# Retention kernel: VectorE's and ScalarE's work of a step in another order

## The chip, the cores and the metric

One NeuronCore of a Trainium2 chip runs the whole program. The metric is the device time of one execution in microseconds; the time before is the median of three runs. Engines are called TensorE (PE, with its weight loads PEld), VectorE (DVE), ScalarE (ACT), GpSimd (POOL) and SyncE (SP).

## The reference

The program is a small hybrid model on one sequence of 2048 tokens of width 128: four layers of retention with an MLP, a mixture of experts, an oscillator attention and the experts again. The change touches retention alone:

```python
for i in range(4):                                   # L = 4, D = 128, H = 8 heads of 16
    x  = layer_norm(X)
    Q, K, V = rotate(x @ Wq[i], cos, sin), rotate(x @ Wk[i], cos, -sin), x @ Wv[i]
    att = einsum('bnhd,bmhd->bhnm', Q, K) * Dm       # Dm: causal, decays by head
    Y  = einsum('bhnm,bmhd->bnhd', att, V)
    Y  = (Y - mean(Y)) * rsqrt(var(Y) + EPS)         # per head
    Yr = (swish(x @ Wg[i]) * (Y * gn_s[i] + gn_b[i])) @ Wo[i] + X
    X  = gelu(layer_norm(Yr) @ W1[i]) @ W2[i] + Yr
```

## The kernel before

Retention works on chunks of 128 tokens, two chunks to a group: 8 groups a layer, 32 groups over four layers. Inside a chunk the scores are masked and multiplied out; between chunks a state of decayed keys times values is handed on. The groups run through a software pipeline. Each engine walks the same loop of 39 steps t = 0 to 38 and does, in a step, its part of several groups of different age: `on(n)` is true where group t - n exists. So in step t the projections belong to group t, the rotation and the scores to t - 1, masks and outputs to t - 2, head variances to t - 3, normalised heads and the Wo projection to t - 5, the MLP to t - 6 and t - 7.

The order of the work is written out by hand: each engine has a function `step` that calls its parts one after another, and every engine executes its own queue strictly in that order. Semaphores join the engines; an instruction that waits holds up all that stands behind it on its engine. An older group's step can be done by one engine while another is already in the next.

In one step VectorE (`step` at L1006) takes row statistics (L861), adds the Wo projection to the residual (`projection_added`, L958), takes the head variances out of PSUM (L984), the MLP's row statistics (L977) and aggregates them (L869). Then comes one chain for the reciprocal roots of all variances of the step: L991 and the eight small instructions of `rsqrt_steps` (L159 to L182), each waiting for the one before. Behind it stand `means` (nmr, L905), the two products of the rotation (`cos_part` L840, `sin_part` L846, both out of PSUM), the key-value sums (`keys_values`, L808, out of PSUM), the two state updates (`new_state`, L815, all tensors in SBUF), the gate (L823, with PSUM), the two masks on half of the heads (`masked`, L795, out of PSUM), the normalised heads (ynT, L945, with PSUM), their gating (gyT, L913, all in SBUF) and the MLP's sum (L831, with PSUM).

GpSimd does three large things in a step, all in SBUF: the sum of the two rotation products (qk, L521), which waits for `sin_part`, and the two masks on the other half of the heads (att, L501), each of which waits for ScalarE's copy of these scores out of PSUM (`raw_scores`, L362, called by `first_raw` and `second_raw`).

ScalarE (`step` at L472) spreads the head scales (head_rs, L394, waits for the chain), copies values and the gate's tanh (`values_copied`, L415 and L416, waits for TensorE's projection of the step before), squares and copies the outputs (L448, L450), normalises four row blocks (xz, L370, waits for nmr), and copies raw scores (L362), transposed rows (`rows_copied`, xzT, L438), queries and keys (`qk_copied`, L431), the MLP's hidden rows (L459) and the queries by head (L468).

TensorE (`step` at L727) turns the scales (L646, waits for head_rs and yT), does the MLP's second product (L631), turns the rows (L659, waits for xz and the gate), the Wo projection (`project`, L614, waits for gyT), turns queries and keys (L669, waits for GpSimd's sum), reads the states (L585, waits for the first state update of the step), then the MLP's first product (L697), the projections (L708, L718, L720), keys by values (L683), head variances (L596), outputs (L570) and scores (L560).

Of the kernel before, what the change touches and what calls it, by code (L numbers as in the profile page):

```python
# [194 lines left out]
def retention(nc, a, xin, resid, out_stats, consts, small, banks, loaded_x, loaded_small, ffn_w, rows_in,  # L195
# [12 lines left out]
    with ctx:  # L208
# [100 lines left out]
        with nc.Block() as blk:  # L309
# [34 lines left out]
            def _(act):  # L344
# [33 lines left out]
                def tables_doubled(t, u, on):  # L378
                    first, last = DOUBLED_FIRST.get(t, (0, 0))
                    tables.doubled(act, first, last)  # L380
# [9 lines left out]
                def scales_spread(t, u, on):  # L390
                    if on(5):
                        wait(act, s["rs_ready"], t + 1)
                        wait(act, s["scale_ready"], t - 5)
                        act.activation(head_rs[:].rearrange("p c (a d) -> p (c a) d", d=DH),  # L394
                                       spread(rs[:, 6:22].unsqueeze(2), 2, DH), ACT.Copy) \
                           .then_inc(s["rs_spread"], 1)
# [9 lines left out]
                def values_copied(t, u, on):  # L406
                    if on(1):
                        g, v = t - 1, (u - 1) % RING
                        wait(act, s["vg_ready"], g + 1)
                        wait(act, s["y_ready"], 2 * g - 6)  # L410
                        wait(act, s["gate_ready"], g - 3)
                        for c in range(2):
                            src = b_xv[:, c * P:c * P + P].rearrange("p (q j d) -> p q j d", q=4, j=2)
                            dst = ve[:, v, c].rearrange("p q e j d -> p q (e j) d")[:, :, 0:4:3, :]
                            act.activation(dst, src, ACT.Copy)  # L415
                        act.activation(th[:, v], b_xv[:, 256:512], ACT.Tanh, scale=0.5).then_inc(s["v_sb"], 1)  # L416
# [5 lines left out]
                def second_raw(t, u, on):  # L422
                    if on(2):
                        raw_scores(t - 2, 1)

                def qk_copied(t, u, on):
                    if on(1):
                        g, v = t - 1, (u - 1) % RING
                        wait(act, s["qkt_ready"], g + 1)
                        wait(act, s["y_ready"], 2 * g - 6)  # L430
                        act.activation(qkT[:, v].rearrange("p a b c -> p (a b c)"), b_wq, ACT.Copy) \  # L431
                           .then_inc(s["qkT_sb"], 1)

                def rows_copied(t, u, on):
                    lo, hi = (0 if on(0) else 2), (4 if on(6) else 2)
                    if hi > lo:
                        wait(act, s["xzt_ready"], t + 1)
                        act.activation(xzT[:, lo:hi].rearrange("p a b -> p (a b)"),  # L438
                                       b_xv[:, lo * P:hi * P], ACT.Identity,
                                       scale=lnsb[:, 0:1], bias=lnsb[:, 1:2]).then_inc(s["xzT_sb"], 1)  # L440
# [30 lines left out]

                def step(t, u, on):  # L472
                    tables_doubled(t, u, on)
                    scales_spread(t, u, on)
                    values_copied(t, u, on)
                    outputs_copied(t, u, on)
                    rows(t, u, on)
                    input_rows(t, u, on)
                    mlp_rows(t, u, on)
                    first_raw(t, u, on)  # L480
                    rows_copied(t, u, on)
                    qk_copied(t, u, on)
                    second_raw(t, u, on)
                    mlp_hidden(t, u, on)
                    queries_by_head(t, u, on)

# [61 lines left out]
            def _(pe):  # L548
# [27 lines left out]
                def states(t, u, on):  # L576
                    if on(2):
                        g, v = t - 2, (u - 2) % RING
                        if on(5):
                            wait(pe, s["yn_ready"], t - 4)  # L580
                        else:
                            wait(pe, s["yT_sb"], g)
                        wait(pe, s["state_ready"], 2 * g + 1)
                        for c in range(2):
                            pe.matmul(b_y[:, c * P:c * P + P], state[:, c], qkT[:, v, 0, c], start=(c == 0),  # L585
                                      stop=False, skip_group_check=True).then_inc(s["state_read"], 1)

                def head_variances(t, u, on):
                    if on(3):
                        g = t - 3  # L590
                        if not on(1):
                            wait(pe, s["var_taken"], t - 3)
                        wait(pe, s["yT_sb"], g + 1)
                        for c in range(2):
                            for q in range(4):
                                ins = pe.matmul(head_var[32 * q:32 * q + 32, c * HEADS:c * HEADS + HEADS],  # L596
                                                sqT[:, c, 32 * q:32 * q + 32], block[:, 0:P:DH],
                                                start=True, stop=True)
                        ins.then_inc(s["var_ready"], 1)
# [62 lines left out]
                def qk_turned(t, u, on):  # L662
                    if on(1):
                        g, v = t - 1, (u - 1) % RING
                        if on(7):
                            wait(pe, s["x_next"], t - 6)
                        wait(pe, s["rot_sum"], g + 1)
                        for n in range(4):
                            ins = pe.transpose(b_wq[:, n * P:n * P + P], qk[:, v, n % 2, n // 2], eye)  # L669
                        ins.then_inc(s["qkt_ready"], 1)  # L670
# [56 lines left out]
                def step(t, u, on):  # L727
                    if t == 4:
                        pe.wait_ge(s["loaded_w"], 16 * N_W)
                    scales_turned(t, u, on)  # L730
                    mlp_down(t, u, on)
                    rows_turned(t, u, on)
                    project(t, u, on)
                    qk_turned(t, u, on)
                    states(t, u, on)
                    mlp_up(t, u, on)
                    queries_keys(t, u, on)
                    values_gate(t, u, on)
                    keys_by_values(t, u, on)
                    head_variances(t, u, on)  # L740
                    both_outputs(t, u, on)
                    both_scores(t, u, on)

# [4 lines left out]
            def _(dve):  # L748
# [126 lines left out]
                def first_keys_values(t, u, on):  # L875
                    if on(2):
                        wait(dve, s["var_ready"], t - 3)
                        keys_values(t - 2, 0)
# [55 lines left out]
                def sin_part(t, u, on):  # L934
                    if on(1):
                        rotate_sin(t - 1)
# [14 lines left out]
                        masked(t - 2, 0)  # L951

                def projection_added(t, u, on):
                    if on(6):
                        g = t - 6
                        x2 = pair(resid, g)
                        wait(dve, s["wo_ready"], g + 1)
                        dve.tensor_tensor(x2, b_og[:, 0:256].rearrange("p (c d) -> p c d", c=2), x2,  # L958
                                          ALU.add).then_inc(s["yr_ready"], 1)
# [45 lines left out]

                def step(t, u, on):  # L1006
                    row_statistics(t, u, on)
                    projection_added(t, u, on)
                    variances_taken(t, u, on)
                    mlp_statistics(t, u, on)  # L1010
                    aggregated(t, u, on)
                    newton = chain_begun(t, on)
                    block_joined(t, u, on)
                    chain_ended(t, newton)
                    means(t, u, on)
                    values_centred(t, u, on)
                    cos_part(t, u, on)
                    sin_part(t, u, on)
                    first_keys_values(t, u, on)
                    second_state(t, u, on)  # L1020
                    first_state(t, u, on)
                    gated_values(t, u, on)
                    second_keys_values(t, u, on)
                    first_scores_masked(t, u, on)
                    heads_normalised(t, u, on)
                    gated(t, u, on)
                    mlp_joined(t, u, on)
                    second_scores_masked(t, u, on)

                run(step)(dve)  # L1030
# [1245 lines left out]
```

## Time and profile before

| what | value |
|---|---|
| median of 3 runs | 663.48 us (660.34 to 666.81) |
| the profiled execution's own time | 663.22 us |
| its span, first to last instruction | 661.4 us |
| mean granted TensorE clock | 0.950 of full speed |
| busy, share of the span: TensorE / VectorE / ScalarE / GpSimd | 81 / 85 / 53 / 32% |

Retention fills the first 402 us or so; behind it come experts, oscillator and experts. A row of an engine in order of time gives start, duration, engine, line, operation, output and inputs; instructions of one line that follow each other are merged into one row with their count (x2), and the time from the first start to the last end. Successive instructions of an engine can overlap by some hundredths of a microsecond, so a start-to-start distance is a little less than a duration. Brackets name idle time before an instruction and what ended it.

### The profile page before, as it was taken

To read this page: it belongs to the slowest core of one execution; us is meant where nothing else is said; L and a number is where in the kernel's file an instruction comes from. 1 tells how busy PE (TensorE), PEld (TensorE's weight loads), DVE (VectorE), ACT (ScalarE), POOL (GpSimd) and SP (SyncE) were. 2 spreads that over 40 slices of the span, in tenths; PEclk is the share of its full clock that TensorE was granted. 3 is DMA by queue.
4 is the path that set the end of the run, shared out by engine and by line. 5 is a ranking of instruction groups with operands and counts; after the bars stand their busy time and mean duration, and the time that the engine had idled before them with its cause. 6 is when DMAs were issued, how large, how long until landed. Compare 5 with 4: busy or idle time off the path is not lost. (4 is left out here: it accounts for less than half of the span.)

```text
span 661.4 us, 15683 instructions
## 1 busy us (share of the span) xinstructions
PE 535.9 (81%) x5236; PEld 416.6 (63%) x5236; DVE 562.5 (85%) x1816; ACT 348.9 (53%) x799; POOL 214.6 (32%) x225
## 2 busy tenths in 40 slices
PE   1767787878787878787878679979939999997994
PEld 1555666666666666666666555669715577655993
DVE  6799999999999999999999667968896899995563
ACT  2655666666665666665665445938633431021770
POOL 2343333333333333333333300717610000045462
PEclk9877899998999998999999889989969999999898
DMA  9959999990000000000000003123120000001325
GB/s 319 375 103 172 173 167 172 166 143 3 1 2 2 2 1 2 1 2 2 2 1 2 1 0 105 52 64 89 49 64 0 0 2 0 1 24 54 89 66 148
DMA packets 61136, 43.41 MB, mean 66 GB/s; under 512 B 4640, under 2 KB 58272, under 8 KB 60800
## 3 DMA queue, kind: packets, MB, share of 16 engines
q1 hardware_dynamic: 56160, 35.42, 27.5%
q0 software_dynamic: 2496, 5.13, 2.3%
q10 hardware_dynamic: 2400, 1.84, 0.9%
q8 instruction: 43, 0.70, 0.5%
q14 instruction: 37, 0.30, 0.2%
HBM read 18.38 MB, written 24.01 MB: 64 GB/s over the span
## 5 line engine op out<-in xcount | busy, mean ns | idle before, releaser
L501 POOL TENSOR_TENSOR att<-att,small 128x512 f32<-128x512 f32 x64 | 81.6, 1275 | 122.6 <-ACT att L362 122.6
L521 POOL TENSOR_TENSOR qk<-cosq,sinq 128x512 f32<-128x512 f32 x32 | 40.6, 1269 | 115.9 <-DVE sinq L846 115.9
L1185 POOL DMA_INDIRECT rows_back<-ffn_yt,ffn_front x46 | 48.4, 1051 | 39.9 <-DVE ffn_yt L1536 34.4
L370 ACT ACTIVATE xz<-resid,nmr,rs 128x128 f32<-128x128 f32 x128 | 53.6, 504 | 7.0 <-DVE nmr L905 7.0
L1365 PE MATMUL banks<-ffn_xtT,ffn_wt 128*128 128x128 f32 x368 | 51.7, 286 | 2.2 <-DVE ffn_hr L1530 2.1
L815 DVE SCALAR_TENSOR_TENSOR state<-kv_sum,small 128x128 f32<-128x128 f32 x64 | 53.1, 867 | 0.0
L614 PE MATMUL banks<-wo,gyT 128*128 128x128 f32 x128 | 22.3, 298 | 35.4 <-DVE gyT L913 35.4
L659 PE MATMUL banks<-small,xz 128*128 128x128 f32 x128 | 22.6, 292 | 33.9 <-DVE gate L823 16.7
L1365 PEld LDWEIGHTS banks<-ffn_xtT,ffn_wt 128*128 128x128 f32 x368 | 47.4, 201 | 2.7 <-ACT ffn_wt L1212 2.3
L431 ACT ACTIVATE qkT<-banks 128x512 f32<-128x512 f32 x32 | 19.1, 598 | 48.3 <-PE banks L669 48.3
L614 PEld LDWEIGHTS banks<-wo,gyT 128*128 128x128 f32 x128 | 17.3, 196 | 41.2 <-issue 41.2
L1037 PE MATMUL banks<-small 128*128 128x512 f32 (+1 forms) x74 | 32.5, 559 | 13.1 <-POOL osc_taps L1608 11.5
L795 DVE TENSOR_TENSOR att<-banks,small 128x512 f32<-128x512 f32 x64 | 43.1, 677 | 0.0
L438 ACT ACTIVATE xzT<-banks,lnsb 128x512 f32<-128x512 f32 (+1 forms) x38 | 27.0, 710 | 30.5 <-PE banks L659 30.4
L1176 POOL DMA_INDIRECT rows_in<-ffn_front,ffn_slot x32 | 32.0, 1000 | 29.0 <-DVE ffn_slot L1448 20.5
L659 PEld LDWEIGHTS banks<-small,xz 128*128 128x128 f32 x128 | 14.1, 145 | 42.0 <-DVE gate L823 24.5
L708 PE MATMUL banks<-wqkvg,xzT 128*128 128x256 f32 x128 | 37.9, 423 | 3.2 <-ACT qkT L431 2.5
L697 PE MATMUL banks<-xzT,w 128*128 128x256 f32 x128 | 38.3, 428 | 0.2 <-ACT xzT L438 0.2
L362 ACT ACTIVATE att<-banks 128x512 f32<-128x512 f32 x64 | 38.2, 596 | 0.0
L1168 POOL MEMSET ffn_all_one<- 128x8 f32 x2 | 0.2, 106 | 115.8 <-POOLq L1600 83.6
L631 PE MATMUL banks<-w,hT 128*128 128x128 f32 x256 | 36.8, 283 | 0.5 <-ACT hT L459 0.5
L560 PE MATMUL banks<-qexp,qkT 32*128 32x256 f32 x512 | 36.7, 400 | 0.0
(260 smaller groups left out, 1503.0 us busy)
## 6 DMA issues: line engine op xcount, KB each, us to landing
rows_in<-zero_rows SPq DMA_DIRECT2D x16, 1032.0 KB, 20.3
shared_tab<-in_rot SPq DMA_DIRECT2D x3, 1024.0 KB, 12.2
routed_sb<-in_routed SPq DMA_DIRECT2D x1, 3072.0 KB, 12.0
ffn_front<-rows_in SPq DMA_DIRECT2D x46, 64.5 KB, 1.9
ffn_yg<-rows_back SPq DMA_DIRECT2D x8, 256.0 KB, 3.7
shared_tab<-in_rot ACTq DMA_DIRECT2D x1, 1024.0 KB, 10.0
w<-in_W SPq DMA_DIRECT2D x2, 512.0 KB, 7.6
times<-in_times SPq DMA_DIRECT2D x1, 1024.0 KB, 4.9
```

Source lines behind the costliest of these rows:

```text
L362: act.activation(att[:, c, HALF:HEADS].rearrange("p (r e) n -> p r e n", e=PER_TILE), b_att[:, 2:4, c], ACT.Copy).then_inc(s["att_raw"], 1)
L370: ins = act.activation(xz[:, n], resid[:, (g % GROUPS) * 2 + n % 2], ACT.Identity, scale=rs[:, n:n + 1], bias=nmr[:, n:n + 1])
L501: pool.tensor_tensor(att[:, c, HALF:HEADS], att[:, c, HALF:HEADS], spread(causal.unsqueeze(1), 1, HALF), ALU.mult) \
L521: pool.tensor_tensor(qk[:, v].rearrange("p a b c -> p (a b c)"), cosq[:].rearrange("p a b -> p (a b)"), sinq[:].rearrange("p a b -> p (a b ...
L614: ins = pe.matmul(b_og[:, c * P:c * P + P], gyT[:, c], wo[:, layer(g), :], start=True, stop=True)
L631: ins = pe.matmul(b_wq[:, c * P:c * P + P], hT[:, f, c * P:c * P + P], w2[:, layer(g), f, :], start=(f == 0), stop=(f == 1 and g < STEPS - ...
L697: ins = pe.matmul(b_xv[:, 256 * f:256 * f + 256], w1[:, layer(g), f * P:f * P + P], xzT[:, 2:4], start=True, stop=True)
L708: ins = pe.matmul(b_wq[:, 256 * c:256 * c + 256], xzT[:, c], wqkvg[:, layer(t), 0:2, :], start=True, stop=True)
L795: dve.tensor_tensor(att[:, c, 0:HALF].rearrange("p (r e) n -> p r e n", e=PER_TILE), b_att[:, 0:2, c], spread(spread(causal.unsqueeze(1).u ...
L815: dve.scalar_tensor_tensor(out=state[:, 1 - c].rearrange("p (q n) -> p q n", q=4), in0=spread(kv_sum[:, c].unsqueeze(1), 1, 4), scalar=chu ...
L1185: pool.indirect_dma_start(rows_back, bass.IndirectOffsetOnAxis(ap=token, axis=0), yt[:, j % RING], None).then_inc(stored[j % RING], 16)
L1365: ins = pe.matmul(banks[:, 2 + v, n * P:n * P + P], wt[:, j % WT_RING, n * P:n * P + P], xtT[:, v], start=True, stop=True)
```

## The change

The instructions stay what they are. On VectorE `projection_added` moves from the start of a step to its end, and by one step, to group t - 5; `mlp_statistics` moves ahead of `variances_taken`; `means` stands behind `cos_part`; the second state update of the older group stands directly behind `sin_part`, the first one behind the normalised heads; the first mask moves towards the end. On ScalarE `values_copied` moves to the front and `second_raw` ahead of `qk_copied`. On TensorE `mlp_up` moves ahead of `states`, and `head_variances` ahead of `keys_by_values`, with the wait that the latter has had.

```diff
@@ -471,16 +471,16 @@
 
                 def step(t, u, on):
                     tables_doubled(t, u, on)
+                    values_copied(t, u, on)
                     scales_spread(t, u, on)
-                    values_copied(t, u, on)
                     outputs_copied(t, u, on)
                     rows(t, u, on)
                     input_rows(t, u, on)
                     mlp_rows(t, u, on)
                     first_raw(t, u, on)
                     rows_copied(t, u, on)
+                    second_raw(t, u, on)
                     qk_copied(t, u, on)
-                    second_raw(t, u, on)
                     mlp_hidden(t, u, on)
                     queries_by_head(t, u, on)
 
@@ -588,7 +588,9 @@
                 def head_variances(t, u, on):
                     if on(3):
                         g = t - 3
-                        if not on(1):
+                        if t < 4:
+                            wait(pe, s["kv_taken"], 2 * (t - 1))
+                        else:
                             wait(pe, s["var_taken"], t - 3)
                         wait(pe, s["yT_sb"], g + 1)
                         for c in range(2):
@@ -732,12 +734,12 @@
                     rows_turned(t, u, on)
                     project(t, u, on)
                     qk_turned(t, u, on)
+                    mlp_up(t, u, on)
                     states(t, u, on)
-                    mlp_up(t, u, on)
                     queries_keys(t, u, on)
                     values_gate(t, u, on)
+                    head_variances(t, u, on)
                     keys_by_values(t, u, on)
-                    head_variances(t, u, on)
                     both_outputs(t, u, on)
                     both_scores(t, u, on)
 
@@ -951,8 +953,8 @@
                         masked(t - 2, 0)
 
                 def projection_added(t, u, on):
-                    if on(6):
-                        g = t - 6
+                    if on(5):
+                        g = t - 5
                         x2 = pair(resid, g)
                         wait(dve, s["wo_ready"], g + 1)
                         dve.tensor_tensor(x2, b_og[:, 0:256].rearrange("p (c d) -> p c d", c=2), x2,
@@ -1005,26 +1007,26 @@
 
                 def step(t, u, on):
                     row_statistics(t, u, on)
-                    projection_added(t, u, on)
+                    mlp_statistics(t, u, on)
                     variances_taken(t, u, on)
-                    mlp_statistics(t, u, on)
                     aggregated(t, u, on)
                     newton = chain_begun(t, on)
                     block_joined(t, u, on)
                     chain_ended(t, newton)
+                    cos_part(t, u, on)
                     means(t, u, on)
                     values_centred(t, u, on)
-                    cos_part(t, u, on)
                     sin_part(t, u, on)
+                    second_state(t, u, on)
                     first_keys_values(t, u, on)
-                    second_state(t, u, on)
-                    first_state(t, u, on)
                     gated_values(t, u, on)
                     second_keys_values(t, u, on)
-                    first_scores_masked(t, u, on)
                     heads_normalised(t, u, on)
+                    first_state(t, u, on)
                     gated(t, u, on)
                     mlp_joined(t, u, on)
+                    first_scores_masked(t, u, on)
+                    projection_added(t, u, on)
                     second_scores_masked(t, u, on)
 
                 run(step)(dve)
```

## Rows read from the trace of the kernel before

**Rows 1.** Busy time by stretch: from:to, length, each engine's busy us, clock, DMA.

```profile
0.00:83.20 83.20, 52.67 (x593) 41.34 (x594) 71.55 (x253) 44.09 (x109) 27.35 (x29) 0.88 1.02 228
83.20:346.50 263.30, 216.12 (x2883) 172.81 (x2883) 251.93 (x764) 164.61 (x408) 91.27 (x72) 0.97 0.29 42
```

Columns behind the length: PE, PEld, DVE, ACT and POOL busy us (instructions), granted TensorE clock, DMA share, GB/s.

**Rows 2.** The same view for two steps, in which a spell of lower clock falls.

```profile
203.83:214.62 10.79, 8.69 (x117) 6.99 (x116) 10.32 (x32) 6.71 (x17) 3.66 (x3) 0.91 0.01 2
214.62:226.40 11.78, 10.20 (x125) 8.22 (x124) 11.30 (x33) 7.17 (x18) 3.95 (x4) 0.93 0.01 1
```

**Rows 3.** VectorE's groups, 83.2 to 346.5 us: count, busy us, mean ns, idle before.

```profile
L815 DVE SCALAR_TENSOR_TENSOR state<-kv_sum,small 128x128 f32<-128x128 f32 x48 | 40.5, 882 | 0.0
...
L991 DVE TENSOR_SCALAR vv<-mv 128x6 f32<-128x6 f32 x24 | 24.8, 1032 | 0.8
```

**Rows 4.** VectorE in order of time, one typical step (start us, us, instruction).

```profile
203.83 1.15 DVE L991 TENSOR_SCALAR vv<-mv 128x6 f32<-128x6 f32 x1
...
206.58 0.18 DVE L182 SCALAR_TENSOR_TENSOR rs<-vt,vy 128x22 f32<-128x22 f32 x1
...
208.08 0.24 DVE L808 SCALAR_TENSOR_TENSOR kv_sum<-kv_sum,small,banks 128x32 f32<-128x32 f32 x1
208.24 1.69 DVE L815 SCALAR_TENSOR_TENSOR state<-kv_sum,small 128x128 f32<-128x128 f32 x2
...
209.58 0.34 DVE L815 SCALAR_TENSOR_TENSOR state<-kv_sum,small 128x128 f32<-128x128 f32 x1
...
210.34 0.68 DVE L795 TENSOR_TENSOR att<-banks,small 128x512 f32<-128x512 f32 x1
...
211.44 0.56 DVE L913 SCALAR_TENSOR_TENSOR gyT<-ynT,gn,gate 128x256 f32<-128x256 f32 x1
211.93 0.41 DVE L831 TENSOR_TENSOR resid<-banks,resid 128x256 f32<-128x256 f32 x1
```

The row at 209.58 is the second of the two instructions at 208.24, asked for alone.

**Rows 5.** GpSimd in order of time, three stretches: one step, 222 us, 362 us.

```profile
203.68 1.27 POOL L501 TENSOR_TENSOR att<-att,small 128x512 f32<-128x512 f32 x1 [2.75 <-ACT att L362]
208.24 1.27 POOL L521 TENSOR_TENSOR qk<-cosq,sinq 128x512 f32<-128x512 f32 x1 [3.30 <-DVE sinq L846]
210.45 1.27 POOL L501 TENSOR_TENSOR att<-att,small 128x512 f32<-128x512 f32 x1 [0.94 <-ACT att L362]
...
222.23 1.26 POOL L501 TENSOR_TENSOR att<-att,small 128x512 f32<-128x512 f32 x1 [1.86 <-ACT att L362]
...
362.53 1.48 POOL L501 TENSOR_TENSOR att<-att,small 128x512 f32<-128x512 f32 x1 [3.88 <-ACT att L362]
```

**Rows 6.** VectorE in order of time at these last two places.

```profile
222.31 1.47 DVE L913 SCALAR_TENSOR_TENSOR gyT<-ynT,gn,gate 128x256 f32<-128x256 f32 x1
...
362.38 0.48 DVE L913 SCALAR_TENSOR_TENSOR gyT<-ynT,gn,gate 128x256 f32<-128x256 f32 x1
```

**Rows 7.** ScalarE in order of time, the step of rows 4.

```profile
207.12 0.43 ACT L415 ACTIVATE ve<-banks 128x128 f32<-128x128 f32 x2
...
207.70 0.40 ACT L448 ACTIVATE sqT<-banks 128x256 f32<-128x256 f32 x1
...
208.23 1.66 ACT L370 ACTIVATE xz<-resid,nmr,rs 128x128 f32<-128x128 f32 x4
209.76 0.61 ACT L362 ACTIVATE att<-banks 128x512 f32<-128x512 f32 x1
211.01 0.78 ACT L438 ACTIVATE xzT<-banks,lnsb 128x512 f32<-128x512 f32 x1 [0.63 <-PE banks L659]
```

**Rows 8.** TensorE in order of time, a step with a stretch without waits.

```profile
216.95 0.69 PE L718 MATMUL banks<-wqkvg,xzT 128*128 128x128 f32 x4
...
221.82 0.63 PE L659 MATMUL banks<-small,xz 128*128 128x128 f32 x4
223.92 0.68 PE L614 MATMUL banks<-wo,gyT 128*128 128x128 f32 x4 [1.47 <-DVE gyT L913]
...
227.10 0.71 PE L718 MATMUL banks<-wqkvg,xzT 128*128 128x128 f32 x4
```

## The prediction

> **What bounds the kernel now.** I read the stretches first, then VectorE's groups, then one step of each engine in order of time, and last two places that show who waits for whom at GpSimd.
>
> By stretch, retention's even part is 83.2 to 346.5 us: 24 steps (the count of L991 [rows 3]) in 263.30 us. VectorE is busy for 251.93 us of it, TensorE for 216.12, ScalarE for 164.61, GpSimd for 91.27, and DMA hardly matters [rows 1]. A typical step takes 10.79 us, with VectorE busy 10.32 and TensorE 8.69. TensorE's clock falls to its lower level, 1.2 GHz, for a spell now and then; a step behind such a fall takes 11.78 [rows 2]. VectorE's idle time is small gaps inside its dependent chain, so **VectorE's own queue sets the step**, and TensorE has about 2 us to spare.
>
> Not all of that VectorE time is work. The group of state updates has a mean of 0.882 us, and the first instruction of the reciprocal-root chain (L991, 6 columns wide) one of 1.032 us [rows 3]. In order of time, the second state update of a step takes 0.34 us where the pair takes 1.69. L991 takes 1.15 us where another link of its chain takes 0.18 [rows 4]. GpSimd explains both [rows 5]. Its sum for the rotation runs from 208.24 to 209.51, and the first state update starts beside it and gets free at its end. Its second mask runs from 203.68 to 204.95, and L991 ends at 204.98. A mask that reads PSUM took its usual 0.68 us at 210.34, beside GpSimd's first mask. So some VectorE instructions whose tensors all lie in SBUF wait for a whole GpSimd instruction. The reader is to see a time that belongs to neither engine's work: per typical step 2 x (0.882 - 0.34) = 1.08 us at the state and 1.15 - 0.18 = 0.97 at the chain. A third, 0.56 - 0.48 = 0.08, falls on gyT [rows 4, 6]. In another step gyT takes 1.47 us, because a mask began at 222.23 and it at 222.31 [rows 5, 6].
>
> **The change, part by part.** No instruction is added or removed, and no DMA is issued or moved; the four lists of a step are reordered on VectorE, ScalarE and TensorE. Times below are moved onto the step of [rows 4], whose last chain link starts at 206.58.
>
> *State update beside the rotation's sum.* After the change the second state update of an older group follows the sine product at once, where the key-value sum stands now: 208.08. GpSimd's sum starts at 208.24 [rows 4, 5]. The update is therefore 0.16 us ahead. Whether that is enough is shown at 362.38: gyT began 0.15 us before a mask, took its bare 0.48 us, and the mask took 1.48 instead of 1.27 [rows 5, 6]. I charge GpSimd 0.1 us for a 0.34 us update. The delayed sum ends near 209.6 and only feeds TensorE's transposes, which wait later for other work anyway, so that costs nothing. The Trainium skill, "SBUF — State Buffer", section "Who interferes with whom", says that issue order decides who blocks, and that the loser of the shared pair is held for a whole instruction; the trace agrees at 222.31, where 0.08 us of lateness cost 0.99 us.
>
> Behind it come a key-value sum, the gate, the other sum and ynT, and then the other state update. From the second state update to gyT, 209.58 to 211.44, the trace has an update, the gate, a sum, a mask and ynT in 1.86 us; less the mask's 0.60, and with a second sum of 0.16 (208.08 to 208.24), that is 1.42 us from one update to the other. So the other update comes at 209.5, or 209.4, since ynT's result is no longer awaited at once. GpSimd's sum is then 0.1 to 0.2 us from its end, and as an update that stood beside a sum ended only 0.15 us behind it, the stall is near nothing. I book the full 1.08 as gained and keep 0.1 for the range.
>
> *The chain beside the second mask.* On ScalarE the second raw copy moves ahead of qk_copied, directly behind rows_copied (L438), so the second mask starts sooner. The xz rows also come sooner: values_copied, 0.58 us from 207.12 to 207.70, stands today between the chain's end and xz, and afterwards ahead of both, where ScalarE idles now [rows 7]. With xz at 207.65 its four instructions end at 209.31, the transposes of about 0.7 us follow, L438 starts near 210.1, the raw copy near 210.8 and the mask 0.69 us later: 211.5 to 212.8. On VectorE the masks of PSUM and projection_added now fill this time, and L991 of the next step comes, if a step is the 8.66 us found below and the rest of the chain takes 206.58 - 204.98 + 0.18 = 1.78, at 206.58 + 8.66 - 1.78 = 213.5. The gain is the full 0.97, with 0.7 us to spare.
>
> *gyT beside the first mask.* gyT now starts behind that state update: 209.4 + 0.27, near 209.7. The first mask starts 2.22 us after xz (208.23 to 210.45), so at 209.87 [rows 5, 7]. gyT is ahead by 0.1 to 0.2 us; gain 0.08.
>
> *projection_added one step earlier.* It now ends a step, so the statistics no longer read a sum just made. Its new wait is for the project matmuls: gyT ends at 210.2, four matmuls of 0.68 us [rows 8] end at 210.9, and VectorE comes to it behind gyT, the joined MLP and a mask, at 209.7 + 0.40 + 0.33 + 0.60 = 211.0 (successive starts come about 0.08 sooner than durations). No wait, but only 0.1 us lies between; behind it stand the second mask and the next step's chain.
>
> *means behind cos.* nmr comes one product later, 0.6 us if that is like a mask of the same width, at about 207.5; ScalarE's xz could not start before 207.65. Nothing.
>
> *TensorE's order.* mlp_up ahead of states, and head_variances ahead of keys_by_values: same matmuls. The new wait for var_taken falls on VectorE's variances of the next step, near 212.9, before TensorE comes to it. Nothing.
>
> **The new floor.** VectorE's step becomes 10.79 - 1.08 - 0.97 - 0.08 = 8.66. TensorE without waits: from L718 at 216.95 to L659 at 221.82 it ran on, 4.87 us; L659 itself 0.53 to the next start; from L614 at 223.92 to the next L718 3.18 us. Sum 8.58 [rows 8]. Two engines are then full at nearly the same length, so I take 8.66.
>
> 24 steps x (10.79 - 8.66) = 51.1 us. A spell at the lower clock adds 11.78 - 10.79 = 0.99 us today, because TensorE catches up. It loses about 10.79 x 0.09 + 11.78 x 0.07 = 1.8 us of matmul time [rows 2], and without spare time all of it shows. The stretch holds (263.3 - 24 x 10.79) / 0.99, about 4, of them: 4 x 0.8 = 3.3 us given back. Some six further steps outside the stretch have most stages running, at 2.1 us of the same stalls each; in the first 83 us the clock is 0.88 and TensorE nearer to its limit [rows 1], so I credit half, 6 us. The drain behind 346.5 is set by waits between engines that stay.
>
> Sum: 51.1 - 3.3 + 6 = 54. The profiled execution took 663.2 us in all (span 661.4), 0.3 below the median; 663.2 - 54 = 609. Predicted: **609 us**.
>
> **Bounds.** Low: TensorE's 8.58 holds about 0.1 us of gaps before L659, so 8.45 per step, all 12 us outside credited and no loss to the clock: 24 x 2.34 + 12 = 68, time 595. High: a whole stall of about 1 us survives in every step (rivals), 631; with the 0.1 us at the state, 634.
>
> **Rivals.**
>
> *gyT loses to the first mask.* The lead is 0.1 to 0.2 us on sums of ten numbers. If TensorE is late with the turned scales, ynT, the state update and gyT shift, and the mask need not. Then gyT waits up to 1.0 us, as at 222.31 [rows 6], project, projection_added and the next chain follow, and the step is 9.66: 24 x 1.13 + 6 - 1 = 32, time 631. Against it: the turned scales would have to be over 0.7 us late, and most of what delays them delays the mask as well. By the rule of the Trainium skill's "SBUF — State Buffer", section "Who interferes with whom", a flipped order costs up to the whole mask, which is this rival.
>
> *The second mask still meets the chain.* It needs 0.7 us of lateness on ScalarE that the chain does not share; then 0.97 comes back: 9.63, about 631. VectorE can't reach the chain before project, which stands behind the transposes that release L438 too, and this ties the two.
>
> *The change does not separate them.* GpSimd's work starts from sin and from ScalarE, both moved, so all three meetings could come back in other places: 10.8 per step, about 660, no change.
>
> *Slower: TensorE's clock.* With TensorE full, the step is 8.58 over the granted clock. At 0.88, as in the first stretch [rows 1], that is 9.75 and the time 663 - 24 x 1.04 - 6 = 632; at 0.79 it is today's step; at 0.75 it is 11.4 and the time 663 + 24 x 0.65 = 679. It decides below 0.79. For it: spells come in steps in which TensorE is busy for 81 and 87% of the time, too [rows 2]. Against it: with them the even stretch still has 0.97 as a mean.
>
> **Chances.** Forecast (steps of 8.4 to 8.9) 0.62; gyT 0.16; chain 0.08; clock between 0.79 and 0.9 0.05; no separation 0.04; slower 0.05. The first four end at or below about 634, so the range 595 to 634 leaves out little more than 1 in 10. A run can tell about 1% from no change: faster 0.90, same 0.04, slower 0.06.
>
> **What would show it.** Right: state updates at about 0.36 us in the mean, L991 near 0.2, gyT near 0.5; a step of about 8.7 us; TensorE's waits for gyT nearly gone and its busy share near its limit; spells at the lower clock costing 1.5 us and more. GpSimd's sum a little above 1.27. Wrong: any of these three VectorE groups still above 0.8, a wait of VectorE at projection_added for L614, or a granted clock below 0.9 in the even stretch.

## The result and the profile after

The changed kernel took 614.94 us as the median of four runs (611.82 to 619.65), the kernel before 663.06 us beside it: a ratio of 0.928 (0.920 to 0.935). The forecast was 609 us. Here and below medians are over all runs, and ratios leave out runs of a kernel that lie more than 1.5% above its fastest. The profiled execution of the changed kernel took 614.01 us with a span of 612.2, against 663.22 and 661.4 before, so 49.2 us are to be accounted for. Lines of the changed kernel behind 591 stand two higher than before (L817 is the state update, L915 gyT, L993 the first link of the chain, L947 ynT).

Busy time by stretch, the changed kernel (columns as in [rows 1]); the stretches are cut at the starts of the chain in steps 8, 15 and 32:

```profile
0.00:78.49 78.49, 50.10 (x591) 38.84 (x592) 61.38 (x253) 44.47 (x109) 28.70 (x29) 0.96 1.03 228
78.49:152.63 74.14, 64.65 (x847) 52.15 (x846) 57.27 (x224) 48.46 (x121) 27.04 (x21) 0.95 1.17 158
152.63:298.68 146.05, 143.99 (x2043) 119.03 (x2042) 137.92 (x540) 115.69 (x289) 65.26 (x51) 1.00 0.01 3
```

One typical step of it, in the same view (answers to [rows 2]):

```profile
204.40:213.00 8.60, 8.47 (x122) 7.00 (x121) 8.14 (x32) 6.83 (x18) 3.86 (x3) 1.00 0.01 2
```

A step takes 8.60 us instead of 10.79. VectorE's busy time fell from 10.32 to 8.14 us, TensorE's only from 8.69 to 8.47, and TensorE now fills 98% of the step. But the 24 steps 8 to 31 are two stretches. The last 17 took 146.05 us, 8.59 each. The first seven took 74.14 us, 10.6 each, with DMA engines full and TensorE busy for 87% of the time. That is 13.9 us above seven quiet steps, and they gained almost nothing on 7 x 10.79 = 75.5 us.

VectorE's groups over these 24 steps (answers to [rows 3]; count, busy us, mean ns, idle before):

```profile
L817 DVE SCALAR_TENSOR_TENSOR state<-kv_sum,small 128x128 f32<-128x128 f32 x48 | 16.5, 344 | 0.0
L947 DVE SCALAR_TENSOR_TENSOR ynT<-banks,gn,yT 128x256 f32<-128x256 f32 x24 | 11.6, 485 | 8.2 <-PE banks L648 7.2
L915 DVE SCALAR_TENSOR_TENSOR gyT<-ynT,gn,gate 128x256 f32<-128x256 f32 x24 | 11.5, 480 | 0.0
L993 DVE TENSOR_SCALAR vv<-mv 128x6 f32<-128x6 f32 x25 | 4.5, 182 | 0.9
```

All three stalls are gone: 0.344 us where 0.882 stood, 0.182 where 1.032 stood, and gyT at its bare 0.48, where the 24 steps before had 0.739 in the mean. GpSimd and VectorE in order of time, one step (answers to [rows 5] and [rows 4]):

```profile
207.85 1.31 POOL L521 TENSOR_TENSOR qk<-cosq,sinq 128x512 f32<-128x512 f32 x1 [3.53 <-DVE sinq L848]
210.06 1.27 POOL L501 TENSOR_TENSOR att<-att,small 128x512 f32<-128x512 f32 x1 [0.90 <-ACT att L362]
211.65 1.27 POOL L501 TENSOR_TENSOR att<-att,small 128x512 f32<-128x512 f32 x1 [0.32 <-ACT att L362]
```

```profile
206.19 0.18 DVE L182 SCALAR_TENSOR_TENSOR rs<-vt,vy 128x22 f32<-128x22 f32 x1
...
207.68 0.34 DVE L817 SCALAR_TENSOR_TENSOR state<-kv_sum,small 128x128 f32<-128x128 f32 x1
...
209.12 0.34 DVE L817 SCALAR_TENSOR_TENSOR state<-kv_sum,small 128x128 f32<-128x128 f32 x1
209.38 0.48 DVE L915 SCALAR_TENSOR_TENSOR gyT<-ynT,gn,gate 128x256 f32<-128x256 f32 x1
...
213.00 0.17 DVE L993 TENSOR_SCALAR vv<-mv 128x6 f32<-128x6 f32 x1
```

The state update at 207.68 is 0.17 us ahead of GpSimd's sum, which takes 1.31 us instead of 1.27. The other one starts 0.04 us before that sum ends and does not grow. gyT is 0.68 us ahead of the first mask. The chain begins at 213.00, 0.08 us behind the end of the second mask at 212.92.

TensorE in order of time, in the first of the two stretches:

```profile
110.74 0.68 PE L585 MATMUL banks<-qkT,state 128*128 128x128 f32 x4 [3.36 <-issue]
111.26 1.15 PE L710 MATMUL banks<-wqkvg,xzT 128*128 128x256 f32 x4
112.20 1.06 PE L720 MATMUL banks<-wqkvg,xzT 128*128 128x128 f32 x4
```

Here TensorE stood for 3.36 us although nothing that the profile shows held it ("issue"). There are two more such waits in this stretch, of 2.00 and 2.59 us, 7.95 us in all, and none behind it. After this one its clock falls: L720 takes 1.06 us here and 0.61 in a quiet step.

### The profile page after: what moved, and what is told of

It reads as the page before. It is cut to its first block and busy times, and to the rows that moved or that the text cites. A ratio compares the mean times of both kernels' runs of the same rounds, so it can differ in the third digit from the quotient of the medians.

```text
span 612.2 us, 15715 instructions
## 1 busy us (share of the span) xinstructions
PE 525.4 (86%) x5236; PEld 413.0 (67%) x5236; DVE 493.7 (81%) x1816; ACT 348.6 (57%) x799; POOL 214.6 (35%) x225
## 5 line engine op out<-in xcount | busy, mean ns | idle before, releaser
L521 POOL TENSOR_TENSOR qk<-cosq,sinq 128x512 f32<-128x512 f32 x32 | 41.9, 1308 | 135.5 <-DVE sinq L848 135.5
L1187 POOL DMA_INDIRECT rows_back<-ffn_yt,ffn_front x46 | 47.1, 1023 | 41.3 <-DVE ffn_yt L1538 40.1
L699 PE MATMUL banks<-xzT,w 128*128 128x256 f32 x128 | 36.6, 408 | 2.7 <-issue 2.4
L415 ACT ACTIVATE ve<-banks 128x128 f32<-128x128 f32 x64 | 14.3, 274 | 40.0 <-PE banks L722 40.0
L1214 ACT ACTIVATE ffn_wt<-routed_sb 128x512 f32 x46 | 28.9, 629 | 11.4 <-PE banks L1376 8.6
L570 PE MATMUL banks<-att,ve 128*32 128x128 f32 x1024 | 35.0, 277 | 0.0
L633 PEld LDWEIGHTS banks<-w,hT 128*128 128x128 f32 x256 | 33.5, 199 | 1.5 <-ACT hT L459 1.3
```

The costliest lines, as they stand in the source:

```text
L521: pool.tensor_tensor(qk[:, v].rearrange("p a b c -> p (a b c)"), cosq[:].rearrange("p a b -> p (a b)"), sinq[:].rearrange("p a b -> p (a b ...
L633: ins = pe.matmul(b_wq[:, c * P:c * P + P], hT[:, f, c * P:c * P + P], w2[:, layer(g), f, :], start=(f == 0), stop=(f == 1 and g < STEPS - ...
L1187: pool.indirect_dma_start(rows_back, bass.IndirectOffsetOnAxis(ap=token, axis=0), yt[:, j % RING], None).then_inc(stored[j % RING], 16)
```

## The experiments

Each theory below speaks of the same two disputes: whether VectorE's gain is the separation from GpSimd, and what the early steps lack. Ratios are to the kernel before, run beside each.

**Only the state updates moved.**

```diff
-                    first_keys_values(t, u, on)
                     second_state(t, u, on)
-                    first_state(t, u, on)
+                    first_keys_values(t, u, on)
...
                     heads_normalised(t, u, on)
+                    first_state(t, u, on)
```

> The kernel before with the two state updates alone moved: the older one directly behind sin, the other behind the normalised heads. Theory (a VectorE instruction that stands beside a GpSimd instruction waits for its end, and the order decides): the state group falls from 0.88 to about 0.35 us, 1.08 us a step; but gyT then comes at about 210.6 on the scale of the step of before, just behind the start of the first mask at 210.45, and takes about 1.4 us instead of 0.56; the chain still meets the second mask. The step stays near 10.6 us and the time near 657. Rival (the state updates were simply long work, or the gain comes with their place in the dependences): the step falls by the whole 1.1 us to 9.7, time about 634, gyT unchanged.

Measured: 625.72 us, ratio 0.942 (0.938 to 0.946). VectorE's groups, 150 to 290 us of this run:

```profile
L991 DVE TENSOR_SCALAR vv<-mv 128x6 f32<-128x6 f32 x15 | 17.1, 1143 | 0.5
L815 DVE SCALAR_TENSOR_TENSOR state<-kv_sum,small 128x128 f32<-128x128 f32 x28 | 9.6, 342 | 0.0
L913 DVE SCALAR_TENSOR_TENSOR gyT<-ynT,gn,gate 128x256 f32<-128x256 f32 x15 | 7.2, 478 | 0.0
```

The state falls and the chain keeps its stall, as the lock on GpSimd's instruction says, but my sum for gyT was wrong. With both updates gone from the middle of the step, gyT comes earlier by more than I had counted: it starts at 206.72 and the mask at 206.93, and the mask waits instead (1.41 us). So the whole gain stays: the step is 9.51 us, 1.28 less: 1.08 at the state, 0.08 at gyT, and 0.1 since ynT's result is no longer awaited at once (the next instruction starts 0.39 us behind ynT instead of 0.50). The 657 us expected for the time missed by as much. This run alone does not separate the theories, as the rival expected much the same time; the next two do.

**Only ScalarE's order changed.**

```diff
-                    scales_spread(t, u, on)
                     values_copied(t, u, on)
+                    scales_spread(t, u, on)
...
-                    qk_copied(t, u, on)
                     second_raw(t, u, on)
+                    qk_copied(t, u, on)
```

> The kernel before with ScalarE's two moves alone: values_copied ahead of the scale spread, the second raw copy ahead of the query-key copy. VectorE's and TensorE's queues are those of before. Theory: the second mask starts about 0.6 us sooner and ends before the chain begins; L991 falls from 1.15 to about 0.2 us, the state updates stay at 0.88 in the mean; step about 9.8 us, time about 637. Rival (VectorE's order alone matters, ScalarE has spare time anyway): step 10.8, no change.

Measured: 639.38 us, ratio 0.964 (0.959 to 0.969), step 10.18 us. VectorE's groups, 150 to 290 us:

```profile
L815 DVE SCALAR_TENSOR_TENSOR state<-kv_sum,small 128x128 f32<-128x128 f32 x28 | 23.6, 882 | 0.0
L913 DVE SCALAR_TENSOR_TENSOR gyT<-ynT,gn,gate 128x256 f32<-128x256 f32 x13 | 12.0, 921 | 0.5
L991 DVE TENSOR_SCALAR vv<-mv 128x6 f32<-128x6 f32 x14 | 2.4, 172 | 0.5
```

VectorE's list of instructions is the old one, and its chain is free of its stall all the same, since GpSimd's second mask comes sooner. A part is given back at a new place: gyT now waits 0.44 us for the first mask. 10.79 - 0.97 + 0.92 - 0.56 = 10.18. This is the gyT rival of the prediction, at work in a kernel that has only half of the change. The time came near the 637 us expected although the step missed its 9.8; the next run shows what made up for it.

**GpSimd's masks half as wide, in the kernel before.** Two of the four heads that GpSimd masks in a chunk are left unmasked.

```diff
-                    pool.tensor_tensor(att[:, c, HALF:HEADS], att[:, c, HALF:HEADS],
-                                       spread(causal.unsqueeze(1), 1, HALF), ALU.mult) \
+                    pool.tensor_tensor(att[:, c, HALF:HALF + 2], att[:, c, HALF:HALF + 2],
+                                       spread(causal.unsqueeze(1), 1, 2), ALU.mult) \
```

> The kernel before, with GpSimd masking two of its four heads of a chunk (the other two are left unmasked), so that its two masks are half as wide; the order of all engines is that of before. Theory (VectorE waits until the GpSimd instruction ends): the masks take about 0.65 us instead of 1.27, L991 about 0.5 instead of 1.15, the state updates stay at 0.88 since the rotation's sum is unchanged; step about 10.1 us, time 645 to 650. Rival (VectorE's long instructions have another cause): nothing changes but GpSimd's time.

Measured: 638.28 us, ratio 0.962 (0.957 to 0.966), step 10.17 us. VectorE and GpSimd, 150 to 290 us:

```profile
L815 DVE SCALAR_TENSOR_TENSOR state<-kv_sum,small 128x128 f32<-128x128 f32 x28 | 23.6, 883 | 0.0
L991 DVE TENSOR_SCALAR vv<-mv 128x6 f32<-128x6 f32 x13 | 7.8, 600 | 0.4
...
L501 POOL TENSOR_TENSOR att<-att,small 128x256 f32<-128x256 f32 x27 | 19.7, 729 | 54.9 <-ACT att L362 54.9
```

The order is untouched; GpSimd's mask lost 0.54 us (1.269 to 0.729), and L991 lost 0.55 (1.15 to 0.60). The state, beside the sum that kept its width, did not move. That shows the cause: VectorE's instruction is held for as long as GpSimd's lasts. The time fell by more than the 645 to 650 us expected. Of the 25.7 us that the span is shorter, 24 steps at 0.62 give 14.9; the spells of lower clock, gone from these steps, some 4.7; and the first eight steps 5.7. ScalarE's order had the same surplus: 24 steps in 243.9 us instead of 263.3, and 7.2 us outside them.

**The projection's sum put back.** In the changed kernel, `projection_added` stands again at the start of a step, for group t - 6:

```diff
-                    if on(5):
-                        g = t - 5
+                    if on(6):
+                        g = t - 6
...
                     row_statistics(t, u, on)
+                    projection_added(t, u, on)
+                    variances_taken(t, u, on)
                     mlp_statistics(t, u, on)
-                    variances_taken(t, u, on)
...
-                    projection_added(t, u, on)
```

> The changed kernel with projection_added back at the start of a step, for group t - 6, and the statistics of the MLP behind the variances as before; all else as changed. Theory (the gain is the separation from GpSimd's work, and the new step of 8.60 us is TensorE's): no stall returns or a small one, since VectorE comes to the chain at nearly the same time; within 1% of 615. Rival (the earlier sum is what shortens the loop over the MLP): the step grows by 0.4 us or more, time 625 and above.

Measured: 610.81 us, ratio 0.920 (0.915 to 0.926), quiet steps of 8.60 us. No loss, so the earlier sum is not where the gain comes from.

**VectorE's chain shortened in the changed kernel.** The last four instructions of the reciprocal root are left out in retention, so that its result is a rough and wrongly scaled root:

```diff
-                    chain = RS_LINKS + 1
+                    chain = 4
...
-                    return rsqrt_steps(dve, vv[:], vy[:], vt[:], s["rs_chain"], chain * t + 1,
+                    return rsqrt_short(dve, vv[:], vy[:], vt[:], s["rs_chain"], chain * t + 1,
```

> The changed kernel with the second half of the reciprocal root left out of retention's chain (its result is then a rough and wrongly scaled root): 0.86 us less VectorE work in each step, nothing else moved. Theory (TensorE sets the new step): in the quiet stretch from 150 us the step stays at 8.5 to 8.6 us, VectorE waits for TensorE instead; time 612 to 616. Rival (VectorE still sets it): the step falls to about 7.8 us and the time to about 595.

Measured: 603.88 us, with runs from 590.4 to 613.53, too far apart for a ratio. The quiet steps tell it: 8.60 us, as before the cut. VectorE's group of ynT, 160 to 286 us:

```profile
L963 DVE SCALAR_TENSOR_TENSOR ynT<-banks,gn,yT 128x256 f32<-128x256 f32 x15 | 7.3, 485 | 13.5 <-PE banks L664 13.5
```

The 0.86 us taken off VectorE turned into 0.9 us of waiting for TensorE's turned scales in each step. TensorE sets the new step. In its profile the gain over the changed kernel lies in the first eight steps (70.9 us against 78.5) and in the last seven (39.9 against 46.8), which suggests that the chain is on the path there; steps 8 to 31 took 224.0 us instead of 220.2.

**The zero rows' writes.** SyncE writes 18 transfers of zero rows for the experts, one behind the other; their packets run from about 40 to 156 us. Six kernels put them elsewhere: as one block from step 16 or from step 8, spread over the steps from step 3 (also in the kernel before), and spread from step 8 (also with the projection's sum put back). Each has one wait more in SyncE's list, as here for the block behind step 16 (9 in place of 17 for step 8; the paced ones have the wait before each of 16 transfers, with 4 + 2k for step 3, or 9 + 3k // 2 for step 8):

```diff
                 sp.wait_ge(s["zeroed"], 5)
+                sp.wait_ge(s["rs_ready"], 17)
                 for rows in rows_in:
```

> The changed kernel with the writes of the zero rows (18 transfers, about 143 us of the DMA engines) held back until VectorE has ended the chain of step 16; nothing else moved. Theory (in the changed kernel TensorE is short of instructions while these writes fill the DMA engines, since its instructions come by the same DMA engines): the steps before 150 us fall from about 10 to 8.6 us, and about 14 steps behind it grow from 8.60 to about 10 instead; TensorE's waits with no releaser move there; time about 615. Rival (the early steps are slow for the falls of TensorE's clock, or for something in the first layers): the early steps stay as they are, the later ones stay at 8.60.

> The changed kernel with the same writes spread over the steps: one transfer of 1 MB every second step, from step 3 to 34. Theory: the DMA engines are busy about half of the time, TensorE's instructions come in time more often, and the early steps fall to 8.6 to 9.3 us without a slow stretch later: 604 to 612. Rival: any DMA beside TensorE costs the same in proportion to its bytes, so the loss is only spread: about 615.

> The kernel before with the same pacing of the zero rows' writes. Both theories: no change within 1% (660 to 667), since VectorE sets the step of 10.79 us there and TensorE's missing instructions hide in its 2 us of spare time. If it is faster by more than 1%, the writes cost the kernel before something as well, and the comparison of the two stretches has to be made again.

> The changed kernel itself, beside the next three on one chip, as their measure: 612 to 618 us; in the stretch before 150 us two to four waits of TensorE of 2 to 3.5 us that end with no releaser, each followed by a fall of its clock; quiet steps of 8.60 us.

> The changed kernel with the zero rows' writes spread over steps 8 to 31, two transfers in three steps, so that the first eight steps have none. Theory (late instructions are an affair of the early steps with the DMA engines full): the early steps fall as with the block held back to step 16 (steps 7 and 8 at 9.4 and 8.8 us instead of 10.8 and 10.0), and none of the steps behind is above 9: 590 to 594, a little below the pacing from step 3. Rival: no difference from that pacing, 592 to 597.

> The changed kernel with the zero rows' writes as one block that begins after step 8's chain (about 80 us) instead of step 16's. It tells whether the place matters. If full DMA engines alone are the cause and the block from step 16 was lucky, steps of 10 us and waits without releaser return between 80 and 220 us: 605 or more. If the cause lies in the first steps together with the block (the instruction stream has no lead yet), the block costs about 1 to 2 us as it did from step 16: 595 to 600.

> The kernel with projection_added back at the step's start, with the writes spread over steps 8 to 31. If that move is worth nothing in the quiet steps (both 8.60), it is within 0.5% of the same pacing on the changed kernel. If the early sum costs or gains in the first and the last steps, 3 us or more lie between the two.

| kernel | median us | ratio to before (95%) | steps 8 to 15, us |
|---|---|---|---|
| changed, writes at once | 614.94 | 0.928 (0.920 to 0.935) | 82.9 |
| changed, once more | 607.90 | 0.917 (0.913 to 0.922) | 81.8 |
| block from step 8 (profile: 612.33) | 606.77 | 0.911 (0.905 to 0.917) | 78.1 |
| block from step 16 | 597.06 | 0.902 (0.898 to 0.906) | 69.8 |
| paced from step 3 | 593.26 | 0.894 (0.890 to 0.898) | 71.2 |
| paced from step 8 | 596.40 | 0.900 (0.896 to 0.904) | 69.8 |
| paced from step 8, projection's sum back | 597.26 | 0.901 (0.897 to 0.905) | 69.5 |
| kernel before, paced from step 3 | 662.37 | 1.001 (0.999 to 1.004) | 88.1 |

The times of the block from step 8 run from 598.35 to 612.33 us, and their ratio can't be told from that of the changed kernel once more; its waits, below, tell more.

Steps 8 to 15 by stretch, in this order: the block from step 16, the pacing from step 3, the block from step 8, and the changed kernel once more (columns as in [rows 1]).

```profile
73.70:143.50 69.80, 68.75 (x961) 56.49 (x960) 64.97 (x256) 54.71 (x137) 30.89 (x24) 1.00 0.01 3
```

```profile
75.40:146.60 71.20, 70.17 (x970) 57.77 (x969) 65.14 (x257) 55.63 (x139) 30.90 (x24) 1.00 0.31 62
```

```profile
75.00:153.10 78.10, 71.98 (x961) 58.55 (x961) 65.09 (x257) 54.78 (x138) 30.94 (x24) 0.96 1.21 178
```

```profile
75.70:157.50 81.80, 72.21 (x962) 58.39 (x961) 65.15 (x258) 54.84 (x137) 30.94 (x24) 0.96 0.97 140
```

The same matmuls take 69.5 to 71.2 us where the DMA engines are idle or less than half busy, and 78 to 83 where they are full. With the writes gone from these steps, TensorE's waits without a releaser are gone too. So the writes cause the loss in the early steps, and pacing them is worth about 2%: 596.4 against 607.9 us on one chip, with intervals that don't touch. Held back to step 8, the block brought such waits at 103, 125, 145 and 165 us, 7.9 us together. The kernel before gained nothing from pacing; it had slack for it. The projection's sum is worth nothing here either.

Several expectations missed. The changed kernel, once more, took 607.90 us where 612 to 618 were expected: two measurements of one kernel lie 1.1% apart, and differences of that size between separate measurements say nothing. Pacing from step 3 gave 593.26 instead of 604 to 612. Pacing from step 8 brought the steps that were expected (9.3 and 8.8 us for steps 7 and 8), but not the time: 596.40 instead of 590 to 594.

My expectation for the block from step 16 failed: the slow steps did not move with it. Its rival failed too, as the early steps did not stay slow. DMA share and clock over steps 16 to 30 of that run:

```profile
143.50:274.00 130.50, 128.09 (x1802) 105.65 (x1801) 122.13 (x481) 102.56 (x256) 57.94 (x45) 1.00 0.93 139
```

130.5 us for 15 steps is 8.70 each, hardly more than the quiet 8.60, with the DMA engines at 0.93. In no profile did a wait without a releaser of over 0.4 us come between 170 us and step 31. The block from step 8 brought the waits back and the block from step 16 did not, so full DMA engines are not enough. TensorE's instruction packets (last section) were late there too, up to 13.2 us apart (198.3 to 211.5), but by the count made there each still landed about 1.4 us or more ahead of its first matmul. Why they came earlier there than in the early steps is open.

## Why the prediction held, and where it did not

**The stalls, and that the order removes them: right**, shown by the half mask and by the two part changes. State 0.344 us (0.36 said), L991 0.182 (0.2), gyT 0.48 (0.5), GpSimd's sum 1.31.

**The margins: wrong sums, right signs.** The prediction let values_copied run ahead of the chain, so that xz would start 0.58 us sooner. It did run ahead, from 205.89 on, but xz did not start sooner: GpSimd's first mask at 210.06 is 3.87 us behind the start of the last chain link at 206.19, and before the change it was 210.45 - 206.58 = 3.87 as well. The squares of the outputs (L448), which stand between, now wait for TensorE's outputs:

```profile
206.48 0.43 ACT L394 ACTIVATE head_rs<-rs 128x256 f32<-128x256 f32 x1
207.31 0.39 ACT L448 ACTIVATE sqT<-banks 128x256 f32<-128x256 f32 x1 [0.40 <-PE banks L570]
...
207.85 1.64 ACT L370 ACTIVATE xz<-resid,nmr,rs 128x128 f32<-128x128 f32 x4
```

So gyT had 0.68 us to spare instead of 0.1 to 0.2, and the chain 0.08 instead of 0.7. The second of these is luck that one more delay on ScalarE would have used up.

**The floor: right for TensorE.** Its 8.58 us stand against a step of 8.60, and the short chain shows that TensorE sets it. VectorE's 8.66, which the sum used, was 0.2 too long: less the waits for TensorE, its queue needs about 8.5. About 0.1 of that is ynT's result, no longer awaited at once, which the floor left out.

**Outside the 24 steps: right in size, with luck.** 6 us said. The first eight steps gave 83.2 - 78.5 = 4.7, and what follows step 31 1.4. In the second profile of the changed kernel the two are 7.5 and 4.5.

**What the full TensorE pays: wrong.** The term was 4 spells at 0.8 us, 3.3 us given back, evenly over the stretch. Measured: none in the 17 quiet steps, and 13.9 us in the seven before them, of which 7.95 are waits without a releaser. Most of the rest is matmuls that took longer, the two falls of the clock among them: 64.65 us busy against 7 x 8.47 = 59.3. The prediction looked at DMA only for the average of the stretch, 0.29, and said that it hardly matters. In the kernel before it is 1.14 from 83.2 to 149 us and 0.01 behind; in the changed one 1.17 over the first seven steps and 0.01 over the others. TensorE's spare 2 us, which the change spends, had been covering it. Less the 4.3 us that the spells cost before, the term is 9.5 us and not 3.3. The shorter step gives back 24 x 0.06 = 1.4, and the 24 steps gave 263.3 - 220.2 = 43.1 us where 47.8 were said. That moves 609 to 614.

**The rivals.** gyT against the mask appeared in the kernel with only ScalarE's order. The clock did not become the limit: 1.00 in the quiet steps and 0.95 in the seven before them.

## What to carry to other kernels

An instruction whose time is long and always ends with another engine's instruction is a place for reordering: find what starts that other instruction, and compute by how much each move leads or trails it, since a stall that is moved can return at the next instruction of the kind. When a change spends the spare time of an engine, look at what that spare time was covering, stretch by stretch and not in the mean; here it was late instructions under a burst of DMA that nobody needed so early, and pacing that burst, which is worthless in the old kernel, gave the new one another 2%.

## What the runs showed of the hardware that was not expected

**DMA can hold TensorE up without touching its data.** Queue 8 carries instructions, 43 packets of 16 KB in the program, about one for each step of 8.6 us in the quiet stretch. From 95.8 to 107.5 us, 11.7 us, none was served, while the zero rows filled the engines; one came in the next 3.2 us, and at 110.74 TensorE went on. The queue table of the changed kernel, 107.5 to 110.74 us:

```profile
q1 hardware_dynamic: 1124, 0.58, 102.2%
q8 instruction: 1, 0.02, 2.5%
...
```

The Trainium skill, "Runtime: NRT & Kernel Launch", section "Instruction fetch mechanics", says that a sequencer fetches its instructions in blocks of 16 KiB over a DMA queue of its own and that the cost is mostly hidden. The packets agree; hidden it is not here, with waits of 2 to 3.4 us.

That queue 8 is TensorE's, and that the wait is for the packet, shows when matmuls are counted. Six profiles of kernels with TensorE's new order have such waits of over 0.4 us in retention, 22 in all. They stand behind 460, 582, 704, 826, 948, 1069, 1191, 1313, 1435 or 1679 matmuls of the program, 121 or 122 apart or twice that, and behind nothing else, though the times differ: behind 948 matmuls at 110.74 us here, and at 110.56, 102.89 and 111.53 in three others. For each of these places it is the same packet in every run (the seventh for 948), and it landed 1.2 to 1.8 us before TensorE went on. One of the 22 stands in the kernel paced from step 3, 1.32 us at 74.68, with the DMA engines at 1.12 from 68 to 72 us. In the kernel before, packets came up to 14 us apart as well (98.5 to 112.5), and no such wait of over 0.4 us stands in its retention: TensorE had the time.

**A TensorE that waits can pay twice.** The wait that ended at 110.74 us was followed by 3.4 us at the lower level of 1.2 GHz (below). Of the 22 waits, eleven lasted 2.3 to 3.4 us. With nine of them came a fall, which began between 1.2 us before their end and 1.4 us behind it; with two, of 2.54 and 2.29 us, none did, nor with any of 2.0 us and less.

```profile
112.04:115.46 3.42, 3.42 (x60) 2.62 (x62) 2.20 (x7) 1.02 (x4) 1.32 (x1) 0.50 1.26 159
```

**The regular spells of lower clock belong to the old step.** The kernel before has about one in four to five steps (0.97 in the stretch, [rows 1]). The part changes, with steps of 9.51 and 10.18 us, have none over 190 us each, and the half masks, with 10.17, none in these steps either; the state updates alone first:

```profile
85.70:276.30 190.60, 173.33 (x2402) 138.08 (x2401) 181.47 (x640) 136.76 (x340) 79.65 (x61) 1.00 0.33 50
```

```profile
82.00:273.00 191.00, 160.85 (x2244) 129.38 (x2236) 182.40 (x596) 130.06 (x319) 72.44 (x57) 1.00 0.35 54
```

In the second, TensorE is busy for 84% of the time and still waits up to 1.5 us for gyT in each step, hardly less idle than before the change. Why 10.79 us has spells and 10.18 has none was not settled.
